# A fractional-Fourier forward stage: the stores of x0 move from GpSimd's queue to SyncE's, and two steps of the polar work change places

## The chip, the cores and the metric

One core of one Trainium2 chip. The metric is the device time of one execution in microseconds, the median of several. The core has five engines with a queue each: PE (TensorE), ACT (ScalarE), DVE (VectorE), POOL (GpSimd) and SP (SyncE), which here only issues transfers. Each works through its own instructions in order; they wait for each other by semaphores. Transfers issued by SP and by POOL run on the same 16 DMA engines.

## The reference

x has 8 images of 192 x 128 x 128, fp32. Two residual layers follow each other. Layer 0 is `x + attention(group_norm(x))`. Layer 1, the one at issue, is `x + L1(group_norm(x))`, cut here to what matters:

```python
x1 = c1x1(x, conv1_w)                        # 192 -> 48 channels
x_0, x_05, x_1 = x1[:, :16], x1[:, 16:32], x1[:, 32:48]
Fre = frft2d(x_05, 0.5);  mag, pha = abs(Fre), angle(Fre)       # spectrum 0: 128 x 128
fre = rfft2(x_1);         fm, fp   = abs(fre), angle(fre)       # spectrum 1: 128 x 65
...                                          # mix mag/pha and fm/fp, transform back
out = c1x1(concat([c1x1(x_0, conv_0_w), ifrft, x_1o]), conv2_w)
```

So of each image the forward stage makes x0 (16 channels, already multiplied by `conv_0_w`), and magnitude and phase of two complex spectra of 16 channels.

## The kernel before

The kernel is four stages, one after the other, each a block that all engines enter and leave together: layer 0 (to about 6010 us), `forward` (6010 to 6881), `mix`, and `inverse_and_project`. Only `forward` is changed.

**An image in `forward`.** It is read as 16 chunks (`NCH`) of 8 rows. Per chunk i:
- SP loads 128 channels of it into `xA` and the other 64, in two parts, into `xB` (lines 1125 and 1127; tiles `fxA`, `fxB` in the profile). There are `XS` = 4 slots, so the load of chunk i waits until PE is done with chunk i - 4.
- PE's `chunk` multiplies it with the 1x1 weights into `pX` (lines 1191, 1195), two buffers. ACT's `move` (line 1282) takes it to `s` (`f_s`), two buffers: x0 in partitions 0 to 15 and 64 to 79, the 32 other channels above. `move(i)` therefore waits until the x0 store of chunk i - 2 has landed (`s_out`).
- The x0 rows are stored to `cat0` by two transfers of 32 KB (`store_x0`, line 1147; `cat<-f_s` in the profile).
- PE's `turn` transposes chunk i - 1 (line 1205) and ACT's `move_turned` (line 1289) collects it in `xT`.

After the 16th chunk PE makes the column transforms (`columns`, line 1216) and ACT moves them to `half` (line 1300).

**The image before.** In the same 16 steps PE makes the row transforms of the image before (`turned`), one piece a step, 8 of spectrum 0 and then 8 of spectrum 1 (`row`, lines 1227 and 1228), and ACT moves them to `Z` (line 1311).

**The polar work.** DVE and ACT turn `Z` into magnitude and phase, a spectrum k at a time, each in five parts: `squares` (ACT: two squares and an abs), `signs` (DVE, 4 steps; the last overwrites `ph` and waits until the older phase there is stored), `root` (ACT: a copy and a Sqrt), `magnitude` and `ratio` (DVE, 7 steps, two of them reciprocals), `angle` (ACT: Arctan), `phase` (DVE, 3 steps). In one loop body ACT does `squares(turned, 0)` after step 7, `root(turned, 0)` after step 8, `squares(turned, 1)` after the columns; and for the image before that (`old`) `root(old, 1)`, `angle(old, 0)` and `angle(old, 1)`. DVE runs through `signs(old, 1)`, `magnitude(old, 1)`, `phase(old, 0)`, `ratio(old, 1)`, `signs(turned, 0)`, `phase(old, 1)`, `magnitude(turned, 0)`, `ratio(turned, 0)`.

**POOL** issues the stores of x0, two transfers a chunk, and between them the stores of magnitude and phase (`store_polar`, line 1140, eight transfers each), written out by hand: the older image's magnitude 1 behind x0 store 5, its phase 0 behind 8, its phase 1 behind 12, and magnitude 0 of `turned` behind the last. Each waits for its DVE step.

**The order of bodies** is that of `lagged`: body 0 has only its chunks, body 1 chunks and the rows of image 0, bodies 2 to 7 (a loop of six) all three images, then two bodies without chunks. "Body b" below is the one whose chunks are those of image b. A function that ACT looks up in a table (Sqrt, Arctan) has its table loaded ahead where another one stands (`ACT_TABLE_LOAD`); one is also loaded at the start of each loop body (line 1266).

Of the kernel before, what the change touches and what calls it, by code (L numbers as in the profile page):

```python
# [23 lines left out]
def apart(eng, passed):  # L24


    eng.sem_inc(passed, 1)


def by_image(eng, B, body, last=None):  # L30

    body(0, None)
    if B > 1:
        with eng.Fori(1, B) as b:
            body(b, b - 1)
    if last:
        last(B - 1)
# [3 lines left out]
R = 8  # L41
NCH = H // R
# [976 lines left out]
FC = C // 12  # L1019
# [12 lines left out]
PV, PA = 14, 6  # L1032
# [4 lines left out]
def pick(t, b):  # L1037

    if isinstance(b, int):
        return t[b]  # L1040
    names = "c d e f"[:2 * (len(t.shape) - 1) - 1]
    return t[bass.ds(b, 1)].rearrange(f"o {names} -> (o {names.split()[0]}) {names[2:]}")
# [14 lines left out]
def forward(nc, ctx, B, x1, gn1, ident, w1, w1_0, w0, b0, fwd, dft, row_f, row_d, cat0, mag, pha):  # L1057
# [8 lines left out]
    XS = 4  # L1066
# [47 lines left out]
    with nc.Block() as block:  # L1114

        @block.sync
        def _(sp):
            for dst, src in CONSTS:
                sp.dma_start(dst, src).then_inc(f_const, 16)

            def body(b, before):
                for i in range(NCH):
                    at_least(sp, x_done, b * NCH + i + 1 - XS)
                    src = pick(x1, b)[:, R * i:R * i + R, :]
                    sp.dma_start(xA[:, i % XS, :], src[0:CA]).then_inc(f_x[i % XS], 16)
                    for h in range(2):
                        sp.dma_start(xB[CB * h:CB * h + CB, i % XS, :], src[CA:C, 4 * h:4 * h + 4]).then_inc(f_x[i % XS], 16)

            by_image(sp, B, body)

        @block.gpsimd
        def _(pool):
            def store_polar(b, k, t, n, dst, out):

                pool.wait_ge(pol_v[k], b * PV + n)
                apart(pool, f_passed)
                d = pick(dst[k], b)
                for q in range(RB):
                    v = t[q * RR:(q + 1) * RR, FIELD[k]].rearrange("r (c w) -> r c w", c=FC)
                    pool.dma_start(d[q].rearrange("c r w -> r c w"), v).then_inc(out[k], 16)  # L1140

            def store_x0(b, i):
                pool.wait_ge(x_moved, b * NCH + i + 1)
                apart(pool, f_passed)
                for g in range(2):
                    dst = pick(cat0, b)[:, R * i:R * i + R, :].rearrange("c (h r g) w -> c h r g w", h=2, r=2)[:, :, :, g, :]
                    pool.dma_start(dst, s[64 * g:64 * g + FC, i % 2, :, :].rearrange("c h (r w) -> c h r w", r=2)).then_inc(
                        s_out[i % 2], 16)

            def body(b, turned, old):  # L1150
                for i in range(NCH):
                    if b is not None:
                        store_x0(b, i)
                    if old is not None and i == 5:
                        store_polar(old, 1, mg, 8, mag, mag_out)
                    if old is not None and i == 8:
                        store_polar(old, 0, ph, PV, pha, pha_out)
                    if old is not None and i == 12:
                        store_polar(old, 1, ph, PV, pha, pha_out)
                if turned is not None:  # L1160
                    store_polar(turned, 0, mg, 8, mag, mag_out)

            lagged(pool, B, body)
            for k in range(2):
                pool.wait_ge(mag_out[k], 16 * RB * B)
                pool.wait_ge(pha_out[k], 16 * RB * B)
                pool.wait_ge(s_out[k], 32 * B * (NCH // 2))

        @block.tensor
        def _(pe):  # L1170
# [83 lines left out]
        def _(act):  # L1254
# [75 lines left out]
            def angle(b, k):  # L1330
                f = FIELD[k]
                act.wait_ge(pol_v[k], b * PV + 11)
                act.activation(t2[:, f], t2[:, f], ACT.Arctan).then_inc(pol_a[k], 1)

            def body(b, turned, old):
                if b is not None:
                    scale_weights(b)
                    take_offset(b)
                for i in range(NCH):
                    if b is not None:  # L1340
                        move(b, i)
                    if b is not None and i:
                        move_turned(b, i - 1)
                    if turned is not None:
                        move_row(turned, i)
                    if old is not None and i == 1:
                        root(old, 1)
                    if old is not None and i == 3:
                        angle(old, 0)
                    if turned is not None and i == 7:  # L1350
                        squares(turned, 0)
                    if turned is not None and i == 8:
                        root(turned, 0)
                    if old is not None and i == 9:
                        angle(old, 1)
                if b is not None:
                    move_turned(b, NCH - 1)
                    move_columns(b)
                if turned is not None:
                    squares(turned, 1)  # L1360
# [3 lines left out]
        @block.vector  # L1364
        def _(dve):

            def step(ins, b, k, n):
                ins.then_inc(pol_v[k], 1)
                dve.wait_ge(pol_v[k], b * PV + n)

            def signs(b, k):
                f = FIELD[k]
                dve.wait_ge(pol_a[k], b * PA + 2)
                step(dve.tensor_tensor(sq2[:, 0, f], sq2[:, 0, f], sq2[:, 1, f], ALU.add), b, k, 1)
                step(dve.tensor_scalar(t2[:, f], Z[:, 0, f], 0.0, None, ALU.is_lt), b, k, 2)
                step(dve.tensor_scalar(t1[:, f], Z[:, 1, f], 0.0, 2 * PI, ALU.is_ge, ALU.mult), b, k, 3)
                at_least(dve, pha_out[k], b * 16 * RB)
                step(dve.scalar_tensor_tensor(out=ph[:, f], in0=t1[:, f], scalar=-PI, in1=t2[:, f], op0=ALU.add,
                                              op1=ALU.mult), b, k, 4)

            def magnitude(b, k):
                f = FIELD[k]
                dve.wait_ge(pol_a[k], b * PA + 5)
                step(dve.tensor_scalar(t1[:, f], mg[:, f], TINY, None, ALU.max), b, k, 5)
                step(dve.reciprocal(t1[:, f], t1[:, f]), b, k, 6)
                step(dve.scalar_tensor_tensor(out=t1[:, f], in0=sq2[:, 0, f], scalar=0.5, in1=t1[:, f], op0=ALU.mult,
                                              op1=ALU.mult), b, k, 7)
                step(dve.scalar_tensor_tensor(out=mg[:, f], in0=mg[:, f], scalar=0.5, in1=t1[:, f], op0=ALU.mult,
                                              op1=ALU.add), b, k, 8)

            def ratio(b, k):
                f = FIELD[k]
                step(dve.scalar_tensor_tensor(out=t1[:, f], in0=ab[:, f], scalar=TINY, in1=mg[:, f], op0=ALU.max,
                                              op1=ALU.add), b, k, 9)
                step(dve.reciprocal(t2[:, f], t1[:, f]), b, k, 10)
                step(dve.tensor_tensor(t2[:, f], sq2[:, 1, f], t2[:, f], ALU.mult), b, k, 11)

            def phase(b, k):
                f = FIELD[k]
                step(dve.tensor_scalar(ab[:, f], ph[:, f], 0.0, 4.0, ALU.is_equal, ALU.mult), b, k, 12)  # L1400
                dve.wait_ge(pol_a[k], b * PA + 6)
                step(dve.scalar_tensor_tensor(out=t2[:, f], in0=ab[:, f], scalar=-2.0, in1=t2[:, f], op0=ALU.add,
                                              op1=ALU.mult), b, k, 13)
                step(dve.tensor_tensor(ph[:, f], ph[:, f], t2[:, f], ALU.add), b, k, 14)

            def body(b, turned, old):
                if old is not None:
                    signs(old, 1)
                    magnitude(old, 1)
                    phase(old, 0)  # L1410
                    ratio(old, 1)
                if turned is not None:
                    signs(turned, 0)
                if old is not None:
                    phase(old, 1)
                if turned is not None:
                    magnitude(turned, 0)
                    ratio(turned, 0)

            lagged(dve, B, body)  # L1420


# [658 lines left out]
```

## Time and profile before

| | |
|---|---|
| median of 3 runs | 8261.41 us (8255.13 to 8268.7) |
| the profiled execution | 8254.19 us, span 8252.6 us |
| busy in the span | PE 7305.1 us (89%), DVE 6970.4 (84%), ACT 3492.4 (42%), POOL 633.8 (8%) |
| granted TensorE clock, mean | 0.949 |

Times of the trace are microseconds from the start of the span. A line of the timeline is: start, duration, engine, source line, operation, tile written <- tile read, count, and in brackets the idle time before it with what ended it. In a row of the windows "(x456)" is a count of instructions. "DMA to landing" is the time from the issue of a transfer until it was seen landed.

### The profile page before, as it was taken

Reading aid. Unit: us, or ns where it says so; the run is one execution under the profiler, and the core shown is the slowest. Engines: PE = TensorE matmul, PEld = TensorE weight load, DVE = VectorE, ACT = ScalarE, POOL = GpSimd, SP = SyncE. Lnnn points to the kernel's source line nnn. Section 1 sums busy time; section 2 is a strip of 40 time slices with the busy share of each in tenths; the row PEclk is TensorE's granted clock in tenths of the full one; section 3 lists DMA queues with packets and bytes.
Section 4 is the critical chain, followed back from the end, with each engine's and each line's share of the span. In section 5 each row is a group of like instructions: output and inputs, shape, how many; then the busy total and the mean of one; then the engine's idle time right before and its main releaser. Section 6 shows DMA issues by size and latency. Waiting matters only on the chain. (4 is left out here: it accounts for less than half of the span.)

```text
span 8252.6 us, 131467 instructions
## 1 busy us (share of the span) xinstructions
PE 7305.1 (89%) x47606; PEld 4424.3 (54%) x47606; DVE 6970.4 (84%) x6662; ACT 3492.4 (42%) x5674; POOL 633.8 (8%) x1118
## 2 busy tenths in 40 slices
PE   5888999999999999999999999999978864977777
PEld 3555555555555555555555555555644432454544
DVE  7998999999899989999998999999527787734444
ACT  3444444444444444444444444444246552221110
POOL 0000000000000000000000000000013331001111
PEclk9999999999999999999999999999988887988888
DMA  4121322233222222222322231222366654579998
GB/s 114 53 56 45 98 76 82 76 90 90 65 82 88 86 76 85 80 73 88 90 80 72 84 90 58 74 71 63 118 187 176 175 123 122 143 169 282 281 292 298
DMA packets 526914, 938.95 MB, mean 114 GB/s; under 512 B 125021, under 2 KB 308750, under 8 KB 506510
## 3 DMA queue, kind: packets, MB, share of 16 engines
q1 hardware_dynamic: 450702, 666.33, 29.1%
q0 software_dynamic: 74112, 264.57, 10.3%
q8 instruction: 354, 5.80, 0.3%
q14 instruction: 210, 1.72, 0.1%
q10 hardware_dynamic: 1536, 0.53, 0.0%
HBM read 586.87 MB, written 277.09 MB: 105 GB/s over the span
## 5 line engine op out<-in xcount | busy, mean ns | idle before, releaser
L781 DVE SCALAR_TENSOR_TENSOR dwo<-y,wdw,dwo 128x1016 f32<-128x1016 f32 (+1 forms) x4096 | 4902.9, 1270 | 94.0 <-ACT dwo L574 94.0
L312 PE MATMUL py<-xA,wqA 128*128 128x512 f32 (+1 forms) x2720 | 1280.3, 593 | 67.4 <-ACT yn L602 27.2
L367 PEld LDWEIGHTS pV<-band,yv 128*128 128x128 f32 x9216 | 1207.7, 191 | 184.5 <-issue 134.0
L367 PE MATMUL pV<-band,yv 128*128 128x192 f32 (+2 forms) x9216 | 1241.5, 294 | 29.3 <-ACT vT L606 27.1
L564 ACT ACTIVATE y<-py 128x512 f32<-128x512 f32 (+1 forms) x1088 | 565.1, 570 | 1032.4 <-PE py L318 1032.4
L318 PE MATMUL py<-xB,wqB 64*128 64x512 f32 (+2 forms) x2720 | 759.2, 620 | 0.0
L312 PEld LDWEIGHTS py<-xA,wqA 128*128 128x128 f32 x2720 | 466.1, 193 | 499.2 <-issue 396.9
L340 PE MATMUL pS<-dwo 64*128 64x128 f32 x8192 | 579.3, 296 | 171.6 <-DVE dwo L781 171.6
L656 ACT ACTIVATE sq<-dwo 128x1024 f32<-128x1024 f32 x512 | 540.1, 1055 | 364.8 <-DVE dwo L781 190.0
L340 PEld LDWEIGHTS pS<-dwo 64*128 64x128 f32 x8192 | 531.0, 205 | 298.4 <-DVE dwo L781 261.7
L574 ACT ACTIVATE dwo<-y,wdw 128x1024 f32<-128x1024 f32 x512 | 558.9, 1145 | 0.0
L1933 DVE TENSOR_TENSOR pxA<-pp,pxA 128x512 f32<-128x512 f32 x256 | 174.1, 689 | 439.2 <-PE pp L1849 439.2
L382 PEld LDWEIGHTS pO<-aT,vT 128*48 128x48 f32 x7520 | 395.0, 124 | 270.3 <-issue 259.7
L1849 PE MATMUL pp<-ct,w2s 96*128 96x512 f32 x768 | 384.6, 640 | 175.2 <-DMA ct<-cat 168.2
L382 PE MATMUL pO<-aT,vT 128*48 128x128 f32 x7520 | 514.5, 280 | 11.5 <-ACT o L620 5.6
L611 ACT ACTIVATE vT<-pV 128x512 f32<-128x512 f32 x256 | 153.0, 598 | 840.8 <-PE pV L367 840.8
L318 PEld LDWEIGHTS py<-xB,wqB 64*128 64x128 f32 x2720 | 217.6, 187 | 479.3 <-issue 475.3
L392 PE MATMUL pP<-o,wp 128*128 128x512 f32 x960 | 446.2, 606 | 0.0
L288 POOL DMA_DIRECT2D sA<-x_in x112 | 63.8, 570 | 4780.3 <-DVE bn L766 4780.3
L348 PE MATMUL pV<-eye,dwo 128*128 128x128 f32 x2048 | 341.3, 290 | 2.9 <-ACT vT L606 2.9
L348 PEld LDWEIGHTS pV<-eye,dwo 128*128 128x128 f32 x2048 | 218.5, 142 | 228.9 <-issue 209.0
L326 PE MATMUL pS<-sq,qkmask 128*32 128x256 f32 x4096 | 330.2, 394 | 7.7 <-ACT sq L656 7.7
(213 smaller groups left out, 7713.1 us busy)
## 6 DMA issues: line engine op xcount, KB each, us to landing
rA<-x_in SPq DMA_DIRECT2D x138, 512.0 KB, 4.5
x<-rA SPq DMA_DIRECT2D x128, 512.0 KB, 2.9
fxA<-x SPq DMA_DIRECT2D x128, 512.0 KB, 4.0
pxA<-x SPq DMA_DIRECT2D x64, 1024.0 KB, 8.8
out<-pxA POOLq DMA_DIRECT2D x64, 1024.0 KB, 6.9
yv<-yn SPq DMA_DIRECT2D x2016, 32.0 KB, 1.9
xA<-x_in SPq DMA_DIRECT2D x112, 512.0 KB, 4.0
sA<-x_in POOLq DMA_DIRECT2D x112, 512.0 KB, 4.1
```

Of the source, the lines that this page charges most:

```text
L312: pe.matmul(py[m][:, 0:k * W], wqA[:, t * 128:t * 128 + 128], xA[s][:, (r0 - first) * W:(r0 - first + k) * W], start=True, stop=False)
L318: pe.matmul(py[m][:, 0:k * W], wqB[half, t * 128:t * 128 + 128], xB[s][half, c:c + k * W], start=False, stop=True).then_inc(y_done, 1)
L340: pe.matmul(pS[a][:, u * W:(u + 1) * W], dwo[64 * a:64 * a + 64, tq, r, :], dwo[64 * a:64 * a + 64, tk, r, :], start=(first and r == 0), s ...
L348: mm = pe.transpose(pV[:, r * 128:(r + 1) * 128], dwo[:, UNITS[u][0], 4 * h + r, :], eye[:])
L367: mm = pe.matmul(pV[:, at:at + part.stop - part.start], block[:, dw:dw + W], band[:, n, dw, part], start=(c == 0 and dw == 0 and part.stop ...
L382: mm = pe.matmul(out[64 * a:64 * a + HC, r * W:(r + 1) * W], vT[:, R * i + 4 * j + r, 2 * p + a, :], aT[:, 2 * p + a, :], start=True, stop ...
L392: mm = pe.matmul(pP[(3 * i + j) % 2][:], wp[:, p, 0:CA], src[:, p, j * 512:(j + 1) * 512], start=(p == 0), stop=(p == 1))
L564: act.activation(y[:, t, r0:r0 + k, :], py[n % 2][:, 0:k * W], ACT.Copy).then_inc(y_moved, 1)
L574: act.activation(dwo[:, t], y[:, t, 1:R + 1, :], ACT.Copy, scale=wdw[:, t, 4:5]).then_inc(centre, 1)
L656: act.activation(sq[:], dwo[:, UNITS[u][k]].rearrange("p r w -> p (r w)"), ACT.Square).then_inc(sq_ready, 1)
L781: dve.scalar_tensor_tensor(out=out, in0=y[:, t, dh:dh + R, lo + dw - 1:hi + dw - 1], scalar=wdw[:, t, 3 * dh + dw:3 * dh + dw + 1], in1=ou ...
L1849: pe.matmul(ps[(PIECES * i + k) % BANKS][:], w[:, q, :], ct[:, s, j * 512:(j + 1) * 512], start=True, stop=True).then_inc(done, 1)
```

## The change

`store_x0` becomes part of SP's queue: after the loads of chunk i SP waits for the move of chunk i - 3 and issues its two x0 stores. POOL keeps the polar stores alone, in the order in which DVE ends them. On ACT `angle(old, 0)` comes after step 1 (it was after step 3) and `root(old, 1)` after step 2 (it was after 1). On DVE `phase(old, 0)` comes ahead of `magnitude(old, 1)`.

```diff
@@ sync
+            def store_x0(b, i):
+                sp.wait_ge(x_moved, b * NCH + i + 1)
+                for g in range(2):
+                    dst = pick(cat0, b)[:, R * i:R * i + R, :].rearrange("c (h r g) w -> c h r g w", h=2, r=2)[:, :, :, g, :]
+                    sp.dma_start(dst, s[64 * g:64 * g + FC, i % 2, :, :].rearrange("c h (r w) -> c h r w", r=2)).then_inc(
+                        s_out[i % 2], 16)
+
             def body(b, before):
                 for i in range(NCH):
...
                         sp.dma_start(xB[CB * h:CB * h + CB, i % XS, :], src[CA:C, 4 * h:4 * h + 4]).then_inc(f_x[i % XS], 16)
+                    if i + 1 < XS:
+                        if before is not None:
+                            store_x0(before, NCH + i + 1 - XS)
+                    else:
+                        store_x0(b, i + 1 - XS)
 
             by_image(sp, B, body)
+            for i in range(NCH + 1 - XS, NCH):
+                store_x0(B - 1, i)
+            for n in range(2):
+                sp.wait_ge(s_out[n], 32 * B * (NCH // 2))
@@ gpsimd
-            def store_x0(b, i):
...
             def body(b, turned, old):
-                for i in range(NCH):
-                    if b is not None:
-                        store_x0(b, i)
-                    if old is not None and i == 5:
-                        store_polar(old, 1, mg, 8, mag, mag_out)
-                    if old is not None and i == 8:
-                        store_polar(old, 0, ph, PV, pha, pha_out)
-                    if old is not None and i == 12:
-                        store_polar(old, 1, ph, PV, pha, pha_out)
+                if old is not None:
+                    store_polar(old, 0, ph, PV, pha, pha_out)
+                    store_polar(old, 1, mg, 8, mag, mag_out)
+                    store_polar(old, 1, ph, PV, pha, pha_out)
                 if turned is not None:
                     store_polar(turned, 0, mg, 8, mag, mag_out)
@@ scalar
                     if old is not None and i == 1:
+                        angle(old, 0)
+                    if old is not None and i == 2:
                         root(old, 1)
-                    if old is not None and i == 3:
-                        angle(old, 0)
@@ vector
                     signs(old, 1)
+                    phase(old, 0)
                     magnitude(old, 1)
-                    phase(old, 0)
                     ratio(old, 1)
```

## Rows read from the trace of the kernel before

**Rows 1.** Timeline of POOL at the stage's end.

```profile
6881.74 2.05 POOL L1499 MEMSET in<- 128x2340 f32 x1 [5.49 <-POOLq L1114]
```

**Rows 2.** Timeline of ACT, body 1: moves 8, 14 and 15; the next body's start.

```profile
6132.06 0.67 ACT L1282 ACTIVATE f_s<-fpX,f_fb 128x512 f32<-128x512 f32 x1
...
6150.68 0.69 ACT L1282 ACTIVATE f_s<-fpX,f_fb 128x512 f32<-128x512 f32 x1 [1.25 <-PE fpX L1195]
...
6153.76 0.69 ACT L1282 ACTIVATE f_s<-fpX,f_fb 128x512 f32<-128x512 f32 x1 [1.25 <-PE fpX L1195]
...
6172.24 1.28 ACT L1266 ACT_TABLE_LOAD   x1
```

**Rows 3.** Timeline of ACT: body 5, and body 7's last instruction.

```profile
6462.03 1.28 ACT L1266 ACT_TABLE_LOAD   x1
...
6475.23 1.06 ACT L1325 ACTIVATE sq<-Z 128x1040 f32<-128x1040 f32 x1
...
6484.47 1.91 ACT L1333 ACTIVATE pt<-pt 128x2048 f32<-128x2048 f32 x1
...
6495.94 0.69 ACT L1282 ACTIVATE f_s<-fpX,f_fb 128x512 f32<-128x512 f32 x1 [1.04 <-PE fpX L1195]
...
6504.34 0.67 ACT L1282 ACTIVATE f_s<-fpX,f_fb 128x512 f32<-128x512 f32 x1
...
6514.08 1.07 ACT L1333 ACTIVATE pt<-pt 128x1040 f32<-128x1040 f32 x1
...
6539.05 0.69 ACT L1282 ACTIVATE f_s<-fpX,f_fb 128x512 f32<-128x512 f32 x1 [10.14 <-DMA cat<-f_s]
...
6750.61 1.06 ACT L1320 ACTIVATE pab<-Z 128x1040 f32<-128x1040 f32 x1
```

**Rows 4.** Windows, body 5: length, busy time by engine, PE clock, DMA share, GB/s.

```profile
core 0: us, PE busy (x) PEld busy (x) DVE busy (x) ACT busy (x) POOL busy (x), PEclk, DMA share, GB/s
6462.00:6559.00 97.00, 77.68 (x456) 42.70 (x456) 76.10 (x30) 56.05 (x85) 37.64 (x64) 0.86 0.66 173
```

**Rows 5.** Waits of the stage, 6010 to 6890 us: total, times, longest.

```profile
ACT f_s L1282 <- DMA cat<-f_s: 95.4, 28, 10.1
...
DVE pt L1384 <- ACT mgs L1328: 62.9, 8, 11.9
DVE phs L1378 <- DMA pha<-phs: 60.3, 6, 11.2
```

**Rows 6.** Timeline of POOL, body 5: phase 1's store and the x0 store behind it.

```profile
6525.05 3.59 POOL L1140 DMA_DIRECT2D pha<-phs  x6 [1.59 <-DVE phs L1404]
...
6530.87 1.15 POOL L1147 DMA_DIRECT2D cat<-f_s  x2 [0.25 <-issue]
```

**Rows 7.** Timeline of DVE: one turn of its loop, and two waits in it.

```profile
6465.46 1.24 DVE L1374 TENSOR_TENSOR sq<-sq 128x1040 f32<-128x1040 f32 x1 [0.53 <-DVE pt L1396]
...
6478.70 0.70 DVE L1384 TENSOR_SCALAR pt<-mgs 128x1040 f32<-128x1040 f32 x1 [9.15 <-ACT mgs L1328]
...
6518.78 2.29 DVE L1378 SCALAR_TENSOR_TENSOR phs<-pt 128x2048 f32<-128x2048 f32 x1 [9.94 <-DMA pha<-phs]
...
6561.52 1.24 DVE L1374 TENSOR_TENSOR sq<-sq 128x1040 f32<-128x1040 f32 x1 [0.53 <-DVE pt L1396]
```

**Rows 8.** SP's issues in body 5, and line 1127's landings over all images.

```profile
6511.08 2.94 SPq L1127 DMA_DIRECT2D fxB<-x  x2
6517.60 0.34 SPq L1125 DMA_DIRECT2D fxA<-x  x1
6518.12 1.13 SPq L1127 DMA_DIRECT2D fxB<-x  x2
...
DMA to landing us min/median/max: 2.8/4.1/9.6
```

**Rows 9.** DMA issues of the page: count, KB each, median us to landing.

```profile
fxA<-x SPq DMA_DIRECT2D x128, 512.0 KB, 4.0
...
yv<-yn SPq DMA_DIRECT2D x2016, 32.0 KB, 1.9
...
cat<-f_s POOLq DMA_DIRECT2D x256, 32.0 KB, 3.3
```

More of the change, by code:

```diff
@@ L1140, in store_polar @@
                     pool.dma_start(d[q].rearrange("c r w -> r c w"), v).then_inc(out[k], 16)
-            def store_x0(b, i):
[L1143 to L1148, printed above, removed]
-            def body(b, turned, old):
-                for i in range(NCH):
-                    if b is not None:
-                        store_x0(b, i)
-                    if old is not None and i == 5:
-                        store_polar(old, 1, mg, 8, mag, mag_out)
-                    if old is not None and i == 8:
-                        store_polar(old, 0, ph, PV, pha, pha_out)
-                    if old is not None and i == 12:
-                        store_polar(old, 1, ph, PV, pha, pha_out)
+            def body(b, turned, old):
+                if old is not None:
+                    store_polar(old, 0, ph, PV, pha, pha_out)
+                    store_polar(old, 1, mg, 8, mag, mag_out)
+                    store_polar(old, 1, ph, PV, pha, pha_out)
                 if turned is not None:
@@ L1166, in _ @@
                 pool.wait_ge(pha_out[k], 16 * RB * B)
-                pool.wait_ge(s_out[k], 32 * B * (NCH // 2))
         @block.tensor
```

## The prediction, made before the changed kernel was run

> **What bounds the kernel now.** The profiled execution took 8254.2 us, its span 8252.6. I read the page's slices first, to find the stage (6010 to 6881 us), then busy times by stretch, the waits of the stage, and the timelines of ACT, POOL, DVE and SP inside one loop body.
>
> The stage ends with every engine meeting: POOL's first instruction of the next stage starts at 6881.74, after a block end [rows 1]. So a microsecond that the forward stage loses is lost to the span. The long loop runs its body six times (images 2 to 7). ACT starts the first at 6172.24 [rows 2] and ends the last at 6751.67 [rows 3]: 579.4 us, 96.6 a body. In one body PE is busy 77.7 us, DVE 76.1, ACT 56.1, DMA 0.66 [rows 4]. None is full, so the body is a ring of waits. The list of waits names its links: ACT's move of x into `f_s` waits 95.4 us for the DMA that stores x0, DVE 62.9 us for ACT's root and 60.3 us for the store of an earlier phase [rows 5].
>
> How the ring closes is read in body 5. At i = 12 POOL comes to the phase store of spectrum 1 and waits for DVE until 6525.05. Only then, at 6530.87, does it issue the x0 store of chunk 13 [rows 6], and ACT's move of chunk 15 stands 10.14 us, to 6539.05 [rows 3]. DVE was late because its step that overwrites `ph` of spectrum 0 waited 9.94 us, to 6518.78, for a store [rows 7] that POOL issues only behind x0 store 8. So ACT waits for POOL, POOL for DVE, DVE for POOL.
>
> I cut ACT's body 5 at its moves [rows 3]: A, start to move 7, 33.9 us; B, move 7 to move 8 (three squares between them), 8.4; C, move 8 to move 15, 34.7; D, the rest (last turn, columns, squares of spectrum 1), 96.6 - 77.0 = 19.6. Body 1 has no older image, so no polar store behind which an x0 store could stand: its C is 6153.76 - 6132.06 = 21.7 and its D 6172.24 - 6153.76 = 18.5 [rows 2]. That is what the same PE work takes when hardly anything waits.
>
> **The change, part by part.**
>
> *x0 stores to SP.* 256 stores of 32 KB leave POOL. On SP each chunk now issues three loads and two stores. Nothing here shows such a store on SP. Its issue is bounded by SP's load issues, 0.34 us for the large one and half of an undisturbed pair's 1.13, 0.57, for a small one [rows 8]; I take 0.5, so 1.0 for two, and 0.1 for the wake (an estimate). Its landing is bounded by 1.9 us (32 KB, SP) and 4.0 (512 KB loads, whose queue it now shares); POOL's own median is 3.3 [rows 9]. I take 4.0, as it is queued behind the load issued just before. SP then works about 1.7 + 1.0 us a chunk, and chunks come every 3.08 us at the densest (6150.68 to 6153.76) [rows 2], so SP keeps up. A buffer of `f_s` is wanted again two chunks later: 6.2 us against 0.7 (move) + 0.1 + 1.0 + 4.0 = 5.8. The waits therefore go, but with only 0.4 us to spare where chunks are dense.
>
> *What queues behind SP's new wait.* SP waits for move i-3 before it issues load i+1. That load's slot is the one that move follows anyway; it is issued up to one move later and still has about three chunks, 9.2 us at the densest, to land in 4.0. PE's chunks, and through them ACT's moves, are what would wait.
>
> *Polar stores.* POOL now only follows DVE's order, so phase 0 is stored when it is ready and the 9.94 us wait on DVE goes; its next landing is wanted more than 20 us later.
>
> *Order on DVE and ACT.* ACT's arctan of spectrum 0 takes the place of the root at i = 1, and the root comes at i = 2. The root holds ACT for a copy, a table load and a Sqrt, 1.06 + 1.28 + 1.07 = 3.4 us, the arctan of spectrum 0 for 1.28 + 1.91 = 3.2 [rows 3] (the Sqrt taken as long as the Arctan of its size). Today they stand two chunks apart and both lie in A. One chunk apart they delay a move by up to 3.2 us, of which two buffers on PE's side and two of `f_s` hide most: I take 0.6 (bounds 0 and 3.2). DVE's wait of 9.15 us for the root [rows 7] is now filled by phase 0, which must first wait for the arctan, done about where the root is done today; the root ends one arctan and one chunk's ACT work later, some 4.8 us. So DVE starts spectrum 1's ratio about when it does now, and this edit alone is worth nothing in the loop.
>
> *Table loads.* Each body loads a table at its start and four times at Sqrt, Arctan, Sqrt, Arctan. In the new order the second Sqrt follows a Sqrt with only copies and squares between, so one load a body, 1.28 us [rows 3], goes; it lies inside C, between two moves, where nothing hides it. The Trainium skill, "ScalarE: Activation LUTs", section "What ACT_TABLE_LOAD costs", adds a drain and puts a switch at about 2.66 us. By it six loads would be worth 16 us instead of 7.7; the trace's 1.28 is what I use.
>
> *The sum for a body.* A: 33.9 + 0.6 = 34.5. B: 8.4. C: body 1's 21.7 has no table load and no arctan of the older image; the new body adds 1.28 + 1.07 [rows 3] = 2.35, and body 1's own x0 wait offsets part, so 23.2 (bounds 21.7 and 24.1). D: 18.5. Together 84.6, against 96.6: 12.0 saved. DVE has 96.06 - 9.15 - 9.94 - 0.53 = 76.4 us of work per body [rows 7]; laid against the ACT times above it still waits some 4 us for the first arctan and 3 for the second, 83.5 in all. So what is late next is PE and ACT's chain, with DVE 1 us behind it; the gain can't pass about 13 a body.
>
> *Contention.* Phase 1's store now runs over moves 11 to 14. When a polar store was on the queues a pair of SP issues took 2.94 us instead of 1.13 [rows 8], and the x0 store issued at 6530.87 landed at 6539.05, 7.0 us after its second issue (about 1.15 later) [rows 3, 6]. Landing in 7.0 leaves the buffer 2.6 us late. I charge 2.0 a body, between 0 and two such delays, 5.2.
>
> *Outside the loop.* Bodies 0 and 1, where x0's round trip is new and no polar store runs: 0 (bounds 7 gained, 8 lost, half a microsecond a chunk of body 0). The last two bodies are DVE's own chain; a table load less in front of an arctan it waits for: 1.3.
>
> Sum: 6 x (12.0 - 2.0) + 0 + 1.3 = 61.3 us. 8254.2 - 61.3 = 8192.9. The runs' median, 8261.4, lies 7.2 above the profiled execution, so I forecast **8200 us**.
>
> **Rivals.**
>
> *The stores land no sooner (contention eats most).* x0 stores, loads and polar stores use one set of DMA engines; if the 7.0 us landings and the 2.94 us issues come from that and not from POOL's order, each of the three polar stores among the moves costs 2.6 us or more, 8 a body instead of 2: 61.3 - 6 x 6 = 25, so 8236. For it: of chunk 15's wait a good part is landing, not issue. Against it: the issue itself came 5.8 us after that phase store's first [rows 6], and on another queue it need not stand behind the polar store's packets. The Trainium skill, "DMA: Bandwidth & Descriptors", section "Issuing engines are not separate DMA queues", says that a DMA moved to another issuer runs on the same 16 engines and saves sequencer time alone. By that alone little would be gained; what speaks against it here is that the x0 store's issue waited behind another store's semaphore.
>
> *The arctan at i = 1 becomes the new wait.* It waits in ACT's order for DVE's ratio of the previous body. I place that about 6 us before ACT arrives; if DVE runs later than that, ACT and PE stand at i = 1, and the block of 3.2 is paid less the 0.6 counted, and about 1 us more of DVE's: 61.3 - 6 x 3.6 = 40, so 8221. For it: DVE is within 1 us of the bound. Against it: DVE loses its 9.94 us wait.
>
> *Slower: loads late behind SP's store wait.* A slot is used every fourth chunk, so four chunk periods can't be shorter than 1.1 (stores) + 1.7 (load issues) + the landing + 3.1 (the chunk that uses it, at most one dense period). Moves 0 to 15 of a forecast body take about 60 us, 4.0 each. To give back the 61 us and 18 more over 128 chunks each must grow by 0.6, to 4.6: a landing of 18.4 - 5.9 = 12.5 us, every time. The longest here is 9.6 and the median 4.1 [rows 8]; from 12.5 on it decides, and would give 8279. Against it, too, stands that only the bodies' second halves have chunks as dense as 3.1.
>
> **How the numbers follow.** Forecast 0.75, contention 0.12, the arctan's wait 0.08, slower 0.03, no change for some cause unseen 0.02. The lower end takes bodies at DVE's bound, no contention and body 0 improved: 6 x 13 + 7 + 1.3 = 86, so 8175, and I go to 8172. The upper end takes in the contention case: 8238. A difference of 0.2% (16 us) is about what this measurement can tell. Faster 0.92, same 0.05, slower 0.03.
>
> **What would show it.** Right: ACT's waits for the x0 store fall from 95.4 to under 30; DVE's wait for the phase store goes; Sqrt's table loads fall by about half; bodies start 83 to 88 us apart; body 0 keeps its length. Wrong: `f_s` still waiting for `cat0` while a polar store runs, PE waiting for `fxA` or `fxB`, or ACT standing at the arctan of i = 1.

## The result and the profile after

The changed kernel took 8222.25 us, the median of five runs (8210.42 to 8227.03), against 8268.7 (8255.13 to 8271.59) for the kernel before on the same chip: a ratio of 0.9946 with the interval [0.9931, 0.996]. It is 46.5 us faster where 61.3 were forecast. The profiled execution took 8210.42 us, 43.8 less than that of before.

Where the 43.8 us came from, by ACT's timeline in both traces: body 0 took 66.95 us instead of 72.8 (5.8 gained), body 1 82.2 instead of 78.9 (3.2 lost), the six loop bodies 546.2 instead of 579.4 (33.2 gained), and the stretch from there to the next stage 128.5 instead of 130.1 (1.5 gained). That is 37.3; the other 6.5 lie outside the stage, where nothing was changed, so they are what differs between two executions. The stages behind this one took between 1364.9 and 1396.2 us in the traces of those kernels here that leave them unchanged, so the total of a single execution says less than its stage and its bodies do. The stage now ends here (POOL's timeline, [rows 1]):

```profile
6843.76 2.05 POOL L1501 MEMSET in<- 128x2340 f32 x1 [9.10 <-POOLq L1114]
```

So the gain is in the loop, and so is the shortfall: 33.2 us where the forecast has 60. First the waits of the stage, 6010 to 6860 us (total, times, longest), which answer to [rows 5]:

```profile
ACT f_s L1284 <- DMA cat<-f_s: 77.6, 22, 6.8
DVE pt L1404 <- ACT pt L1335: 76.5, 14, 11.8
...
PE fpX L1193 <- DMA fxB<-x: 37.0, 23, 4.4
...
DVE pt L1386 <- ACT mgs L1330: 1.4, 6, 0.2
```

DVE's waits for the root and for the older phase's store, 62.9 and 60.3 us before, are gone; it stands for the arctan instead. ACT's wait for the x0 transfers fell only from 95.4 to 77.6, and PE has a new one, for the loads of x. One loop body again, the one of image 5, as window (answers to [rows 4]) and on ACT (answers to [rows 3]): its start, moves 7 and 8, moves 13 to 15, and the next start.

```profile
core 0: us, PE busy (x) PEld busy (x) DVE busy (x) ACT busy (x) POOL busy (x), PEclk, DMA share, GB/s
6446.23:6536.87 90.64, 76.63 (x456) 42.16 (x456) 75.00 (x29) 56.06 (x84) 18.24 (x32) 0.90 0.69 185
```

```profile
6446.23 1.28 ACT L1268 ACT_TABLE_LOAD   x1
...
6483.43 0.69 ACT L1284 ACTIVATE f_s<-fpX,f_fb 128x512 f32<-128x512 f32 x1 [2.83 <-issue]
...
6491.01 0.69 ACT L1284 ACTIVATE f_s<-fpX,f_fb 128x512 f32<-128x512 f32 x1 [0.35 <-DMA cat<-f_s]
...
6508.76 0.69 ACT L1284 ACTIVATE f_s<-fpX,f_fb 128x512 f32<-128x512 f32 x1 [2.84 <-DMA cat<-f_s]
...
6515.71 0.69 ACT L1284 ACTIVATE f_s<-fpX,f_fb 128x512 f32<-128x512 f32 x1 [5.54 <-DMA cat<-f_s]
...
6517.53 0.69 ACT L1284 ACTIVATE f_s<-fpX,f_fb 128x512 f32<-128x512 f32 x1 [0.41 <-issue]
...
6536.87 1.28 ACT L1268 ACT_TABLE_LOAD   x1
```

In the forecast's four parts this body has A 37.2, B 7.6, C 26.5 and D 19.3, 90.6 in all. Over the six bodies the means are 37.9, 7.2, 27.1 and 18.8, against a forecast of 34.5, 8.4, 23.2 and 18.5 before contention: A and C are too long, by 3.4 and 3.9. Next, POOL's stores of the same body (answers to [rows 6]) and four rows of SP's queue (answer to [rows 8]):

```profile
6469.71 4.33 POOL L1156 DMA_DIRECT2D pha<-phs  x7 [0.19 <-issue]
6479.13 5.01 POOL L1156 DMA_DIRECT2D mag<-mgs  x8 [5.09 <-DVE mgs L1390]
6503.01 4.69 POOL L1156 DMA_DIRECT2D pha<-phs  x8 [18.87 <-DVE phs L1406]
6522.08 4.96 POOL L1156 DMA_DIRECT2D mag<-mgs  x8 [14.38 <-DVE mgs L1390]
```

```profile
6469.11 0.83 SPq L1125 DMA_DIRECT2D cat<-f_s  x2
...
6473.10 3.11 SPq L1125 DMA_DIRECT2D cat<-f_s  x2
...
6503.43 0.88 SPq L1125 DMA_DIRECT2D cat<-f_s  x2
...
6506.86 1.64 SPq L1125 DMA_DIRECT2D cat<-f_s  x2
```

An undisturbed pair of x0 stores is issued in 0.83 us, and so is the first one here, begun just as POOL starts a polar store; the other three, begun during one, took 3.11, 0.88 and 1.64. The landing is stretched more: move 14's wait of 5.54 us is for the store of chunk 12, which SP began to issue at 6506.86, behind phase 1's store (6503.01 to 6507.70). The move starts at 6515.71, 8.85 us later, and only 1.64 of these are the issue. PE stands behind the second and the third store, for the loads that SP issues after its x0 stores:

```profile
6489.80 1.98 PE L1193 MATMUL fpX<-fxA,f_sA 128*64 128x256 f32 x8 [3.06 <-DMA fxB<-x]
...
6515.10 1.08 PE L1193 MATMUL fpX<-fxA,f_sA 128*64 128x256 f32 x8 [3.46 <-DMA fxB<-x]
```

DVE in the same body (answers to [rows 7]): no wait for a store; 9.57 us for the arctan, then the root is there.

```profile
6463.55 2.29 DVE L1404 SCALAR_TENSOR_TENSOR pt<-pab,pt 128x2048 f32<-128x2048 f32 x1 [9.57 <-ACT pt L1335]
6468.41 0.70 DVE L1386 TENSOR_SCALAR pt<-mgs 128x1040 f32<-128x1040 f32 x1 [0.24 <-ACT mgs L1330]
```

The transfers issued from 6160 to 6700 us (count, KB each, median us from issue to landing; answers to [rows 9]):

```profile
fxB<-x SPq DMA_DIRECT2D x184, 128.0 KB, 4.3
cat<-f_s SPq DMA_DIRECT2D x192, 32.0 KB, 2.8
pha<-phs POOLq DMA_DIRECT2D x48, 128.0 KB, 4.7
mag<-mgs POOLq DMA_DIRECT2D x40, 128.0 KB, 3.7
mag<-mgs POOLq DMA_DIRECT2D x48, 65.0 KB, 6.1
pha<-phs POOLq DMA_DIRECT2D x48, 65.0 KB, 6.2
```

By its median the x0 store lands sooner from SP (2.8 against 3.3), but in the five full bodies the latest took 9.4 us. The odd pair is the last: spectrum 1's stores have half the bytes of spectrum 0's and land later. A row of spectrum 1 has 65 numbers, so its pieces in DRAM are 260 bytes, where spectrum 0's are 512.

### The profile page after: what moved, and what is told of

The parts are those of the page before. It is cut to its first block and busy times, and to the rows that moved or that the text cites. A ratio compares the mean times of both kernels' runs of the same rounds, so it can differ in the third digit from the quotient of the medians.

```text
span 8208.8 us, 131328 instructions
## 1 busy us (share of the span) xinstructions
PE 7288.5 (89%) x47606; PEld 4410.4 (54%) x47606; DVE 6970.8 (85%) x6662; ACT 3480.9 (42%) x5666; POOL 487.1 (6%) x862
```

## The experiments

Each was timed in five rounds beside the kernel before. The theory: the forecast's sum of 84.6 us a body holds, and contention with the polar stores (they, the x0 stores and the loads hold each other up) costs far more than the 2.0 charged, because two `f_s` buffers are too few to hide it and SP issues loads late. Rivals: the arctan at i = 1, DVE, the edit of the order, or POOL's order itself sets the body. Ratios are to runs of the kernel before on the same chip, whose median moved by some us; the row "before" is the one beside the changed kernel. In the table "body" is the mean of the first five loop bodies, and the last two columns are ACT's waits for the x0 stores that hold `f_s` and PE's waits for loads of x, as totals over these five, in us. They come from one profiled execution of each kernel, and single bodies of one trace lie up to about 4 us apart, so that differences of 1 to 2 us a body need the ratio beside them.

| kernel | median | ratio, interval | body | ACT for x0 stores | PE for loads |
|---|---|---|---|---|---|
| before | 8268.7 | 1 | 97.0 | 64.4 | 0 |
| changed | 8222.25 | 0.9946 [0.9931, 0.996] | 91.5 | 67.6 | 28.1 |
| 1 stores alone | 8217.55 | 0.9948 [0.9934, 0.9961] | 90.1 | 25.9 | 6.7 |
| 2 order alone | 8243.68 | 0.9986 [0.9977, 0.9995] | 95.4 | 29.9 | 0 |
| 3 thin polar | 8191.16 | 0.9914 [0.99, 0.9927] | 85.1 | 12.9 | 0 |
| 4 four buffers | 8193.44 | 0.992 [0.9907, 0.9934] | 87.7 | 0 | 26.2 |
| 5 thin, old order | 8201.22 | 0.9931 [0.9918, 0.9945] | 87.5 | 4.1 | 0 |
| 6 loads first | 8214.32 | 0.9952 [0.9938, 0.9965] | 89.1 | 58.0 | 0 |
| 7 four, loads first | 8180.36 | 0.9909 [0.9894, 0.9924] | 84.0 | 0 | 0 |
| 8 and paced | 8176.89 | 0.9899 [0.9883, 0.9914] | 83.9 | 0 | 0 |
| 9 thin spectrum 1 | 8184.56 | 0.991 [0.9892, 0.9928] | 84.8 | 29.3 | 0.8 |
| 10 arctan early | 8186.18 | 0.9911 [0.9895, 0.9928] | 84.1 | 0 | 0 |
| 11 long pieces | 8192.04 | 0.9917 [0.9903, 0.9931] | 86.4 | 35.4 | 0.7 |
| 12 before, four buffers | 8191.8 | 0.9927 [0.9913, 0.9942] | 87.4 | 0 | 0 |

**1. The stores alone.** x0 from SP; ACT's and DVE's order as before, POOL's accordingly.

```diff
@@ gpsimd
-                    store_polar(old, 0, ph, PV, pha, pha_out)
                     store_polar(old, 1, mg, 8, mag, mag_out)
+                    store_polar(old, 0, ph, PV, pha, pha_out)
@@ scalar, vector
...
```

> The x0 stores on SP, POOL with the polar stores alone (magnitude 1, phase 0, phase 1, magnitude 0), but ACT's and DVE's order as before the change. If the gain comes from taking x0 out of POOL's queue, as forecast, nearly all of the 46 us stays: 8222 to 8230 against 8269 before, bodies near 91 us, 15 table loads for Sqrt. Rival: the new order of arctan, root and phase carries a good part of the gain; then 8240 or more.

The time is that of the changed kernel, as far as the two ratios can tell. Waits in the five bodies (total, times, longest):

```profile
DVE pt L1386 <- ACT mgs L1330: 51.8, 5, 13.3
...
ACT f_s L1284 <- DMA cat<-f_s: 25.9, 6, 5.8
```

DVE stands for the root again and ACT's wait for the stores is less than half of the changed kernel's, at much the same body. In the old order DVE's wait hides part of what contention costs in the new one: thinning the polar stores takes 2.6 us off a body here (90.1 to 87.5, run 5), and 6.4 there (run 3). The stores alone give all of the changed kernel's gain.

**2. The order alone.** x0 stays on POOL, phase 0 behind x0 store 5 and magnitude 1 behind 8; ACT and DVE as changed.

```diff
                     if old is not None and i == 5:
-                        store_polar(old, 1, mg, 8, mag, mag_out)
+                        store_polar(old, 0, ph, PV, pha, pha_out)
                     if old is not None and i == 8:
-                        store_polar(old, 0, ph, PV, pha, pha_out)
+                        store_polar(old, 1, mg, 8, mag, mag_out)
...
```

> Only ACT's and DVE's order is the new one; x0 stays on POOL, with phase 0's store behind x0 store 5 and magnitude 1's behind 8. As forecast, the order alone is worth nothing: 8262 to 8269, bodies 96 to 97 us. Rival: phase 0 is stored some 15 us earlier, DVE no longer waits some 10 us for it and the ring through POOL opens without x0 on SP; then bodies of about 92 us and 8235 to 8245.

1.6 us a body are gained and 0.14% of the time: more than expected and less than the rival has, with an interval clear of 1, but below the 0.2% that counts as a difference here. ACT's waits for the x0 stores fall by half and the body hardly, so a wait listed is not a body's loss: run 9 has as much of it (29.3) and a body of 84.8. The places among the x0 stores were chosen by hand, so this is one such order, not the best.

**3. Thin polar stores.** In the loop two of the 16 rows of each polar transfer are stored.

```diff
+                    rows = RR if isinstance(b, int) else 2
-                    v = t[q * RR:(q + 1) * RR, FIELD[k]].rearrange("r (c w) -> r c w", c=FC)
-                    pool.dma_start(d[q].rearrange("c r w -> r c w"), v).then_inc(out[k], 16)
+                    v = t[q * RR:q * RR + rows, FIELD[k]].rearrange("r (c w) -> r c w", c=FC)
+                    pool.dma_start(d[q][:, 0:rows, :].rearrange("c r w -> r c w"), v).then_inc(out[k], 16)
...
```

> The changed kernel, in whose loop each polar transfer carries 2 of its 16 rows (the other rows of these images are left out, and the mixing stage reads the last image's spectra for every image); transfers, waits and order are the same. Theory A: the polar stores' packets on the shared DMA engines hold up x0 stores and loads, 6.4 us a body. Then bodies fall from 91.0 to 84 to 86 us and the time by 30 to 40 us, to 8182 to 8192; ACT's waits for x0 stores fall under 20 us. Theory B: SP's own order (loads issued behind the wait for a move, x0 stores queued behind loads) makes the waits. Then bodies stay at 89 to 91 us and the time at 8212 or more.

85.1 us a body, and PE no longer waits for a load. With the same instructions, semaphores and order, the bytes and pieces of the polar stores cost 91.5 - 85.1 = 6.4 us a body. (In runs 3, 5 and 9 the mixing stage reads the last image's spectra for every image, so there the body is a safer thing to compare than the median.)

**4. Four buffers of `f_s`.** The stores are issued as before, but a move waits for the store of chunk i - 4.

```diff
+    SB = 4
...
-    s = sb("f_s", [128, 2, 2, 256])
+    s = sb("f_s", [128, SB, 2, 256])
...
-                at_least(act, s_out[i % 2], 32 * (b * (NCH // 2) + i // 2))
+                at_least(act, s_out[i % SB], 32 * (b * (NCH // SB) + i // SB))
...
```

> The changed kernel with four buffers of f_s instead of two, so that a move needs the store of four chunks earlier. Theory A (packets of polar stores delay x0 stores and loads alike): the waits for x0 stores go to zero, PE's waits for loads (some 40 us in the loop) stay; bodies 87 to 88 us, 8200 to 8206. If the waits for x0 stores were the whole loss: bodies 84 to 85, 8182 to 8188. If the loads late in SP's order were the whole loss: bodies stay near 91, 8215 to 8222.

ACT's wait is gone and 91.5 - 87.7 = 3.8 us a body with it, though the x0 stores land no sooner (by the median 3.8 us, against 2.8). What is left shows on PE, in the five bodies:

```profile
PE fpX L1194 <- DMA fxB<-x: 26.2, 12, 3.2
```

**5. Thin stores in the old order.** Run 3 with ACT's, DVE's and POOL's order of run 1.

```diff
+                    rows = RR if isinstance(b, int) else 2
...
-                        angle(old, 0)
-                    if old is not None and i == 2:
                         root(old, 1)
+                    if old is not None and i == 3:
+                        angle(old, 0)
...
```

> As the run with 2 of 16 rows in each polar transfer of the loop, but with ACT's and DVE's order as before the change. Theory A': without the packets PE's and ACT's chain is 85 us, and the old order leaves DVE the bound, because DVE stands some 10 us for the root in each body (60 us in the loop): bodies 89 to 91, the time 25 to 35 us above that of the run with the new order. Rival: the order is worth nothing at all; bodies stay at 85.

87.5 against run 3's 85.1: without contention the edit of the order is worth 2.4 us a body, less than this expectation had; the two intervals touch. In the changed kernel it is worth nothing (run 1).

**6. Loads first.** SP issues x0 store i - 4 behind the loads of chunk i, not i - 3, so it waits for a move that lies one chunk further back.

```diff
-                    if i + 1 < XS:
+                    if i < XS:
                         if before is not None:
-                            store_x0(before, NCH + i + 1 - XS)
+                            store_x0(before, NCH + i - XS)
                     else:
-                        store_x0(b, i + 1 - XS)
+                        store_x0(b, i - XS)
...
```

> The changed kernel with SP's store one chunk later in its order: load i, then the store of chunk i-4, so that no load stands behind the wait for a move that is still to come. Theory A (packets): PE's waits for loads (32 us in the loop) shrink by the part that was late issue, ACT's waits for x0 stores (78 us) grow, as each store now stands behind a load just issued; bodies 90 to 94 us, 8215 to 8240. Theory B (SP's order makes the waits): bodies 86 to 88, 8190 to 8203.

Neither theory's range was met. PE's wait for loads goes (28.1 to 0), and 91.5 - 89.1 = 2.4 us a body; body 0 gives 3.5 of it back (70.45 us for 66.95), and the stage is 8.4 us shorter. The ratio, 0.9952 against 0.9946, does not show that. ACT's wait stays, in the five bodies:

```profile
ACT f_s L1284 <- DMA cat<-f_s: 58.0, 19, 5.0
```

**7. Both: four buffers and loads first.**

```diff
+    SB = 4
...
-                        store_x0(b, i + 1 - XS)
+                        store_x0(b, i - XS)
```

> Four f_s buffers and the loads first in SP's order. With four buffers bodies were 87.7 us and PE still waited 29 us in the loop for loads. If those waits come from late issue behind the store's wait: bodies 85 to 86, 8180 to 8188. If they come from the packets of the polar stores alone: no change from four buffers, 8190 to 8200.

84.0 us a body, with every polar store as it was. The body from 6421.10 on ACT, cut as before:

```profile
6421.10 1.28 ACT L1269 ACT_TABLE_LOAD   x1
...
6455.31 0.69 ACT L1285 ACTIVATE f_s<-fpX,f_fb 128x512 f32<-128x512 f32 x1 [1.04 <-PE fpX L1198]
...
6463.71 0.67 ACT L1285 ACTIVATE f_s<-fpX,f_fb 128x512 f32<-128x512 f32 x1
...
6486.01 0.69 ACT L1285 ACTIVATE f_s<-fpX,f_fb 128x512 f32<-128x512 f32 x1 [1.25 <-PE fpX L1198]
...
6504.47 1.28 ACT L1269 ACT_TABLE_LOAD   x1
```

A 34.2, B 8.4, C 22.3, D 18.5: the forecast's 34.5, 8.4, 23.2 and 18.5 almost to the number. The moves now wait for PE alone. This is a version that beats both kernels: its interval lies below the changed kernel's.

**8. And paced.** Run 7, with two polar transfers a move instead of eight at once, for the older image's three stores.

```diff
+                    if now is not None and q % 2 == 0:
+                        pool.wait_ge(x_moved, now * NCH + at + q // 2)
...
```

> As the run before it, and the older image's three polar stores are spread: two of the eight transfers after each of four moves, instead of eight at once. Theory A: the same packets, but never more than two transfers at once, hold loads up less; bodies 84.5 to 85.5 us and 8175 to 8185, the level of the run without the packets. Rival: the packets cost the same wherever they are, or phase 0's later landing holds DVE: no better than four buffers with the loads first.

83.9 us a body: nothing more is gained there, and its interval and run 7's overlap.

**9. Thin stores of spectrum 1 alone.**

```diff
+                    rows = RR if isinstance(b, int) or k == 0 else 2
...
```

> The changed kernel, where in the loop only spectrum 1's polar stores (runs of 65 numbers, 65 KB a transfer) carry 2 of 16 rows; spectrum 0's (runs of 128, 128 KB) are whole, and mixing reads the last image's spectra for every image. Whole stores left bodies at 91.5 us, thinned ones at 85.1. If what holds up x0 and the loads is the count of short runs, alike in both spectra, and two of the three stores among the moves are spectrum 1's: bodies 86.5 to 87.5 and 8195 to 8205. If it is bytes: phase 0's 1 MB is as much as both of spectrum 1's, so bodies 88 to 89 and 8205 to 8212.

84.8 us a body, below what either theory expected: all of the 6.4 comes with spectrum 1's two stores, which carry a third of the polar bytes (65 of 193). SP's longest issue above (3.11 us) lies beside phase 0's store, but with spectrum 1's stores thinned nothing of that is seen in the body.

**10. The arctan early.** Run 7 with the arctan after step 0 and the root after step 1.

```diff
-                    if old is not None and i == 1:
+                    if old is not None and i == 0:
                         angle(old, 0)
-                    if old is not None and i == 2:
+                    if old is not None and i == 1:
                         root(old, 1)
```

> Four f_s buffers, loads first, and the arctan of spectrum 0 after step 0, the root of spectrum 1 after step 1. Bodies without it are 84.0 us, of which DVE waits some 3.3 us for that arctan. If DVE's chain is the bound there: bodies 81 to 82, 8160 to 8172. If PE's and ACT's chain is as long (forecast: 84.6), or ACT now stands at the arctan for DVE's ratio of the body before: bodies 84 to 87, 8178 to 8195.

84.1 against 84.0. DVE waits less for the arctan (19.2 us in five bodies instead of 38.9), and stands for ACT's squares in its place (21.6 instead of 2.9):

```profile
DVE sq L1377 <- ACT sq L1322: 21.6, 5, 4.5
DVE pt L1405 <- ACT pt L1336: 19.2, 9, 5.3
```

So less waiting for the arctan buys nothing: the chain of PE and ACT ends a body of 84, not DVE.

**11. Long pieces for spectrum 1.** The same bytes, transfers and places, in pieces of 4160 bytes.

```diff
+                    if k == 1:
+                        flat = d[q].rearrange("c r w -> (c r w)").rearrange("(r x) -> r x", r=RR)
+                        pool.dma_start(flat, t[q * RR:(q + 1) * RR, FIELD[k]]).then_inc(out[k], 16)
+                        continue
```

> The changed kernel, with the polar results of spectrum 1 stored as one contiguous piece of 4160 bytes per row in place of 16 pieces of 260 bytes; the number of transfers, their bytes, their issuer and their places among the moves are those of the changed kernel, and the values of spectrum 1 stand in DRAM in another order of channels and rows (x0 and the inverse stage read nothing of them). Theory, that the loss of 6.4 us a body comes from the shortness of the 260-byte pieces: the loop bodies take 84.5 to 86 us, the waits of f_s for x0's transfers shrink from 78 us to about 30, and the time is 8182 to 8195 us, as where the stores of spectrum 1 were thinned. Rival, that their bytes or their place among the x0 stores and loads cost it: bodies 90 to 91.5 us and 8212 to 8222 us.

86.4 us a body, 0.4 above the range of the theory and 3.6 below the rival's; the time is in the theory's range. Its transfers of 6160 to 6700 us:

```profile
fxB<-x SPq DMA_DIRECT2D x184, 128.0 KB, 3.8
cat<-f_s SPq DMA_DIRECT2D x192, 32.0 KB, 2.8
...
mag<-mgs POOLq DMA_DIRECT2D x48, 65.0 KB, 3.9
pha<-phs POOLq DMA_DIRECT2D x48, 65.0 KB, 4.0
```

The same 65 KB land in 3.9 us instead of 6.1, and the loads beside them in 3.8 instead of 4.3. So 91.5 - 86.4 = 5.1 of the 6.7 us that run 9 saves come from the pieces being short, and so many (256 a transfer instead of 16; no run tells the length from the number). The other 1.6 may be the bytes, but the intervals of runs 9 and 11 overlap, so that is not shown.

**12. The kernel before with four buffers**, x0 still in POOL's queue, nothing else changed.

```diff
-    s = sb("f_s", [128, 2, 2, 256])
+    s = sb("f_s", [128, 4, 2, 256])
...
```

> The kernel before, with four buffers of f_s and nothing else changed: the x0 stores stay in GpSimd's queue behind the polar stores, in the old order. Theory, that the ring of ACT, POOL and DVE cost what the forecast says, and that the two buffers close it as much as the queue does: ACT's waits for the x0 transfers go almost to nothing, DVE still stands about 9 us for the root and some for the store of phase 0, so DVE sets the end, and the loop bodies take 90 to 93 us, for 8215 to 8238 us: a change of two buffers to four would do what the changed kernel did. Rival, that only another queue frees the x0 stores, because POOL still comes to them late: bodies 95 to 97 us and 8245 to 8260 us.

Both expectations missed: 87.4 us a body and 8191.8 us, better than either. DVE's waits in five bodies:

```profile
DVE phs L1379 <- DMA pha<-phs: 46.1, 5, 10.2
DVE pt L1385 <- ACT mgs L1329: 16.6, 5, 13.2
...
```

DVE's wait for the older phase's store is about what it was (49.1 in the kernel before) and costs nothing here. The wait for the root shrank by itself, from 52.6 to 16.6, with no edit of any order. So of the three links of the ring it is enough to cut ACT's, and buffers cut it without another queue. A reason stands in the trace of the kernel before, over its five bodies:

```profile
POOL pha L1140 <- DVE phs L1404: 5.1, 4, 1.6
```

POOL hardly waited for DVE's phases, about 1 us a body. In body 5 it was late to the x0 store of chunk 13 mostly by issuing the polar store ahead: in [rows 6] it stood 1.59 us for DVE, then it was 5.8 us from the phase store's first transfer to the x0 store, and 8.2 more until ACT saw that landed. The point estimate (0.9927) lies below the changed kernel's 0.9946, but the intervals overlap. Against run 4 (87.7 us, the same buffers with the whole change) it shows that with four buffers, and the loads where the change has them, the move to SP adds nothing that can be told.

## Why the prediction came out as it did

The direction and the range held: 8222.25 lies in 8172 to 8238, in its upper half. One term of the sum was mis-sized, two steps that were argued as free were not, and one link of the ring was nearly none. There is luck in the number: of the 43.8 us between the two traces the loop gave 33.2, bodies 0 and 1 gave 2.6 that were not forecast, and 6.5 lie outside the stage. Of the signs of being right two came (DVE's wait for the phase store, Sqrt's loads) and three did not: the waits for x0 stores, the bodies (91.0 us apart, not 83 to 88) and body 0, which is 5.8 us shorter. Of the three signs of being wrong two came: `f_s` waits for `cat0` behind a polar store, and PE waits for `fxB`.

**The ring** had two of its three links. ACT waited for POOL's x0 stores, and POOL's came late; but "POOL for DVE" was 5.1 us in five bodies, and the row it was read from has 1.59. The forecast counted DVE's 9.94 us for the phase store as part of what must go; in run 12 it stayed, and the body fell to 87.4. Also, D before, 19.6, was had by taking body 5's parts from the mean body of 96.6: body 5 itself is 98.6 long (6462.03 to 6560.60), and its D 21.6. The sum does not hang on it, as the saving is counted from the mean.

**The x0 stores on SP.** The issue (0.83 for a pair, forecast 1.0) and the landing (2.8, forecast 4.0) were priced too high, if anything. "The waits therefore go" failed: it was argued for undisturbed stores, and the waits fell to 77.6, not under 30. The 0.4 us to spare that the step itself found was no match for landings of up to 9.4 us and issues of up to 3.11.

**What queues behind SP's wait** was costed at nothing, with 9.2 us for a load of 4.0. PE waited 28.1 us in five bodies, and run 6 takes back 2.4 us a body by moving the stores one chunk back. The mechanism stood in the text, as what would be late; the price was missing.

**Polar stores and order.** DVE's wait for the phase's store went, and the order was worth nothing in the changed kernel, as forecast; it is worth 1.6 a body with the old queues (run 2) and 2.4 where contention is gone (runs 3 and 5), which the step didn't see. The block of arctan and root in A cost little: A is 34.8 on average over five bodies of run 7 (forecast 34.5).

**Table loads.** Sqrt's fell from 15 to 8, as forecast, at 1283 ns each in both traces; what their removal alone gives was not timed. The drain that the Trainium skill, "ScalarE: Activation LUTs", section "What ACT_TABLE_LOAD costs", adds does not show on ACT's timeline here: in the body above the copy ahead of the root's load ends at 6465.98, the load begins at 6466.01 and takes 1.28 us, and the Sqrt begins at 6467.30.

**The sum without contention**, 84.6, is within 0.6 of what run 7 (84.0), run 9 (84.8) and run 3 (85.1) measure.

**Contention is the step that failed.** It was charged 2.0 us a body, at most 5.2 for two late buffers, and measures 6.4 (run 3) to 6.7 (run 9). Six bodies at 4.4 to 4.7 more are 26 to 28 us, which is the loop's shortfall of 26.8. The charge was for one late store of x0 a body, at most two, at 2.6 us. The changed kernel has 19 such waits in five bodies, 67.6 us, nearly four a body of 3.6 us on average. The charge left out, too, that a load issued behind a late store is late (28.1 us on PE), and that stores in 260-byte pieces hold up their neighbours more than stores of twice the bytes in 512-byte pieces (run 9). The Trainium skill, "DMA: Bandwidth & Descriptors", section "Specifications", asks for at least 512 bytes a piece for the full rate; the 65 KB that land in 6.1 us, and in 3.9 as long pieces, agree.

**The rivals.** The contention rival had 8 a body and 8236: its mechanism, at nearly its size. The arctan rival gave 8221, the measured time to within 2 us, and yet it is not what happened: in no loop body does a wait stand ahead of ACT's arctan (in the one above its table load at 6460.31 follows the row before it at once), and putting the arctan elsewhere changed nothing in the version of run 7 (run 10). A time that fits shows no mechanism. The loads were late, as the slower rival has it, but with a median of 4.3 us, far from its 12.5.

**Outside the loop** the forecast was 0 and 1.3: measured are 5.8 gained in body 0, 3.2 lost in body 1, 1.5 gained at the end. Body 1 has no polar store until its end. Part of its loss goes with PE's granted clock: over this body that was 0.95 and PE was busy for 72.54 us, before 0.98 and 70.67, and run 4, whose body 1 is 79.0, has 0.98 and 70.81. That is 1.9 of the 3.2 us. From 6090.90 to 6092.90, 4 us into the body, the grant was 0.50 (1.2 GHz); at the same place of the body before it was 1.00 (2.4 GHz), though in both PE had worked 1.13 of the body's first 2 us and all of the next 2. Why it differed, and the rest of the loss, was not settled: runs 7 and 12, with four buffers as well, have 82.1 and 80.5.

## What to carry to other kernels

When a store is moved to another queue, price its landing and what is issued behind it while the other queue's transfers run, not in a quiet stretch; and look early at the length of the pieces that these write, which was most of the cost here. Before reordering queues, ask how many buffers stand behind the wait: here two more buffers alone gave at least as much as the change, and buffers, loads first and the change together gave 0.9909. Where a ring of waits is found, add up each link over many bodies before calling it one, and try the cheapest cut first: one can be enough.

## What the hardware showed beside that

An issue on SP can be slowed while POOL's transfers run: an undisturbed pair of x0 stores took 0.83 us, and pairs begun during a polar store's issue up to 3.11 in the body shown.

Where there were fewer waits, PE's own work was shorter as well. In the five bodies PE's 2280 matmuls were busy 384.25 us at a granted clock of 0.88 in the kernel before, and 363.94 at 0.94 in run 7; both are means over stretches at 2.4 GHz and at 1.2. So 4.1 of the 13.0 us by which a body is shorter there are PE's own work, at the higher clock. The windows over five bodies, before and run 7:

```profile
6172.24:6657.36 485.12, 384.25 (x2280) 212.05 (x2280) 374.88 (x140) 288.45 (x425) 186.17 (x320) 0.88 0.65 173
```

```profile
6168.92:6588.80 419.88, 363.94 (x2280) 199.81 (x2280) 369.18 (x140) 282.65 (x421) 90.91 (x160) 0.94 0.75 200
```
